# Interaction operands of a recommendation tower by DMA in runs of 39 fields, instead of picked by matmuls

## The chip, the cores and the metric

The kernel runs on one core of a Trainium2 chip. The metric is the device time of one execution in microseconds (us), median of three runs.

## The reference

2,048 rows; each looks up 39 fields of 16 numbers in 39 tables, `e[b, f, d]`. Two interaction layers follow, then a tower of three dense layers:

```python
x = x_emb                                   # e, (B, 39, 16)
for W in (W0, W1):                          # (128, 39*39), (128, 128*39)
    inter = (x[:, :, None, :] * x_emb[:, None, :, :]).reshape(B, last * F, D)
    x = jnp.einsum('bid,hi->bhd', inter, W)
    outs.append(x.sum(axis=-1))
...
h = jnp.concatenate([z, dense_ctx], axis=1) # 256 + 16
h = jnp.maximum(h @ W_top1 + b_top1, 0.0)   # 512
h = jnp.maximum(h @ W_top2 + b_top2, 0.0)   # 256
y = h @ W_top3
```

## The kernel before

A tile is 128 rows, there are 16; two tiles are a pair, and share the dense layers. A tile has four blocks of 32 rows; a block's 32 rows x 16 numbers are 512 columns. Everything between the engines is ordered by semaphores and by the order in which each engine's program is written; a loop body covers a pair (8 blocks), in slots of half a block, and `stage` says how many slots a step lags.

*Lookup.* 14 of the tables are small (1,000 rows). Seven of these are looked up by matmuls of one-hot columns (VectorE `compare` L542, TensorE `look_up` L674), the other 32 by indirect DMAs of GpSimd, 128 runs of 64 bytes each (L352). ScalarE and VectorE split the embedding into three bf16 parts, and TensorE turns it (L682) into `embT`, fields by columns.

*First layer.* It needs the products of all 741 pairs of fields and the 39 squares. Five lists of 128 fields (`OPERANDS`) are such that lists 0 and 1 times lists 2, 3 and 4 have each pair once: six chunks of 128 products. TensorE picks an operand by a matmul with a 0/1 matrix, `choose` (L709), into a ring of two double banks of PSUM. ScalarE keeps operands 0 and 1 in `opA`; VectorE multiplies in place, two chunks at once (L603, 1,024 columns), ScalarE rounds the product to `hi`, VectorE subtracts for `lo` (L614), and TensorE adds three matmuls of 512 columns per chunk to `px` (L724, L725, L728). The next pick into a bank waits for its `lo`. The squares go alongside (L719).

*Second layer.* As a Gram product: `x1` is turned (L823), the block's embedding is got in rows by four products with `match` (L826, `erow`), eight DMAs of SP place it on the diagonal of `diag` (L320), and `correlate` (L737) makes for each row its 128 x 40 matrix in `mid`, in two halves, which ScalarE copies to `gram`. The 40th column is ones and gives the sum over d. Then `second` (L753) adds 39 matmuls of 128 columns per tile; each fp32 matmul is two instructions.

*Dense layers.* Per pair: 28 matmuls (L854, L856), relu on ScalarE (L514, L515), h1l on VectorE (L662), 24 matmuls (L868), relu, 2 matmuls (L875).

Of the kernel before, what the change touches and what calls it, by code (L numbers as in the profile page):

```python
# [940 lines left out]
```

## Time and profile before

| | |
|---|---|
| median of 3 runs | 890.95 us (889.25 to 891.42) |
| the profiled execution | 888.96 us |
| its span, first to last instruction | 887.1 us |
| mean granted clock of TensorE | 0.987 of 2.4 GHz |
| busy: TensorE, VectorE, ScalarE, GpSimd | 772.7, 635.5, 586.4, 485.8 us |

Busy time is the union of an engine's instructions. Matmuls overlap in the array, so a TensorE that is busy may still do little in that time: the start of one matmul to the start of the next is its price, not its duration. "Idle before" is the time in which an engine stood still ahead of a group, with what ended it; PEld is TensorE's loading of weights.

### The profile page before, as it was taken

How to read it: one execution, taken by the hardware profiler on the slowest of the kernel's cores; microseconds unless marked ns; L12 is line 12 of the kernel's file. 1: busy time of each engine (PE TensorE's matmuls, PEld its weight loads, DVE VectorE, ACT ScalarE, POOL GpSimd, SP SyncE). 2: the span in 40 equal slices, each digit the busy share in tenths (PEclk: the TensorE clock that was granted, in tenths of full speed). 3: DMA queues.
4: the chain of work that ended last, by engine and by line, in shares of the span. 5: the costliest groups of instructions: out<-in, count | busy, mean ns of one | idle time of the engine just before them, and what ended most of it. 6: DMA issues, size and time to landing. Idle time of an engine off the chain costs nothing.

```text
span 887.1 us, 16988 instructions
## 1 busy us (share of the span) xinstructions
PE 772.7 (87%) x6032; PEld 608.0 (69%) x6032; DVE 635.5 (72%) x701; ACT 586.4 (66%) x901; POOL 485.8 (55%) x502
## 2 busy tenths in 40 slices
PE   0247777899999999999999999999999999999997
PEld 0225555677777777777777777777777777778777
DVE  2767677688776877778777778778777778777720
ACT  1445667576767768676777768676767768676842
POOL 6877776574737567475737566475737576000000
PEclk9999898999999999999999999999999999999999
DMA  8501111110101111110101111110101111000000
GB/s 174 169 8 21 16 23 13 22 16 12 24 12 24 12 21 14 18 17 11 22 12 24 12 22 12 22 14 11 22 12 24 13 22 12 9 9 9 8 9 2
DMA packets 63713, 20.59 MB, mean 23 GB/s; under 512 B 51917, under 2 KB 62507, under 8 KB 63474
## 3 DMA queue, kind: packets, MB, share of 16 engines
q1 hardware_dynamic: 47746, 16.07, 8.0%
q0 software_dynamic: 15936, 4.11, 5.8%
q8 instruction: 19, 0.31, 0.1%
q14 instruction: 12, 0.10, 0.0%
HBM read 14.87 MB, written 0.01 MB: 17 GB/s over the span
## 4 chain that ended last, share of the span: by engine, by line
PE 52%; DVE 21%; ACT 12%; issue 10%; POOL 3%; DMA 1%; SPq 0%; ACTq 0%; DVEq 0%; POOLq 0%
PE acc L753 9%; DVE ring L603 8%; PE ring L709 7%; PE px L724 6%; PE mid L737 6%; PE px L725 6%; PE px L728 6%; DVE lo L614 6%; ACT hi L366 5%; DVE onehot L542 5%; POOL emb L352 3%; PE acc L868 3%; ACT parts L366 2%; PE mid L823 2%; PE mid L682 2%
## 5 line engine op out<-in xcount | busy, mean ns | idle before, releaser
L352 POOL DMA_INDIRECT emb<-in_tbl,idx x498 | 485.6, 975 | 265.1 <-issue 196.5
L603 DVE TENSOR_TENSOR ring<-ring,opA 128x1024 f32<-128x1024 f32 x192 | 229.8, 1226 | 100.1 <-PE ring L709 93.7
L366 ACT ACTIVATE hi<-ring 128x1024 fp32r<-128x1024 f32 x192 | 196.7, 1025 | 136.2 <-DVE ring L603 103.4
L614 DVE TENSOR_TENSOR lo<-ring,hi 128x1024 fp32r<-128x1024 f32 x192 | 229.3, 1221 | 24.9 <-ACT hi L366 21.5
L724 PE MATMUL px<-hi,w0h 128*128 128x512 f32 x384 | 176.0, 458 | 0.0
L709 PE MATMUL ring<-embT,c 117*128 117x512 bf16 x320 | 116.4, 398 | 47.0 <-DVE lo L614 38.7
L753 PE MATMUL acc<-gram,w1T 128*128 128x128 f32 x1170 | 155.2, 284 | 0.0
L725 PE MATMUL px<-hi,w0l 128*128 128x512 f32 x384 | 153.9, 401 | 0.0
L753 PEld LDWEIGHTS acc<-gram,w1T 128*128 128x128 f32 x1170 | 138.7, 193 | 8.1 <-issue 8.1
L366 ACT ACTIVATE gram<-mid 128x640 f32<-128x640 f32 x128 | 90.4, 706 | 63.7 <-PE mid L737 62.6
L728 PE MATMUL px<-lo,w0h 128*128 128x512 f32 x384 | 121.0, 397 | 0.0
L737 PE MATMUL mid<-diag,xT 64*128 64x160 f32 x1024 | 104.2, 321 | 8.8 <-ACT gram L366 5.8
L737 PEld LDWEIGHTS mid<-diag,xT 64*128 64x128 f32 x1024 | 74.1, 186 | 50.5 <-issue 38.6
L709 PEld LDWEIGHTS ring<-embT,c 117*128 117x128 bf16 x320 | 27.6, 98 | 90.6 <-DVE lo L614 50.1
L724 PEld LDWEIGHTS px<-hi,w0h 128*128 128x128 f32 x384 | 74.4, 194 | 18.1 <-issue 1.1
L728 PEld LDWEIGHTS px<-lo,w0h 128*128 128x128 f32 x384 | 73.8, 192 | 17.1
L725 PEld LDWEIGHTS px<-hi,w0l 128*128 128x128 f32 x384 | 74.2, 193 | 14.7
L366 ACT ACTIVATE opA<-ring 128x1024 f32<-128x1024 f32 x64 | 66.0, 1031 | 27.2 <-PE ring L709 26.2
L542 DVE TENSOR_SCALAR onehot<-idb,c 125x896 bf16<-125x896 f16 x144 | 54.0, 448 | 4.8 <-DMA c<-in_c 4.5
L674 PE MATMUL mid<-tparts,onehot 125*128 125x48 bf16 x896 | 27.1, 187 | 27.4 <-DVE tparts L572 27.4
L674 PEld LDWEIGHTS mid<-tparts,onehot 125*128 125x128 bf16 x896 | 26.8, 99 | 29.5 <-DVE tparts L572 27.4
L612 DVE TENSOR_TENSOR sq<-ring,sq 32x512 fp32r<-32x512 f32 x64 | 44.1, 689 | 2.0
(100 smaller groups left out, 808.1 us busy)
## 6 DMA issues: line engine op xcount, KB each, us to landing
diag<-erow SPq DMA_DIRECT2D x512, 10.0 KB
emb<-in_tbl,idx POOLq DMA_INDIRECT x498
idb<-in_idsT SPq DMA_DIRECT2D x14, 218.8 KB
w1T<-in_W1T SPq DMA_DIRECT2D x1, 2496.0 KB, 12.0
idb<-in_idsT SPq DMA_DIRECT2D x2, 437.5 KB
gram<-in_tabs SPq DMA_DIRECT2D x1, 875.0 KB
gram<-in_denseT SPq DMA_DIRECT2D x1, 640.0 KB, 21.6
gram<-in_W_top SPq DMA_DIRECT2D x1, 512.0 KB, 12.5
```

The source lines that it names most:

```text
L352: pool.indirect_dma_start(out=emb[:, n, f - LOOK, :], out_offset=None, in_=tables[f], in_offset=bass.IndirectOffsetOnAxis(ap=idx[:, n, f:f ...
L366: return act.activation(dst, src, ACT.Copy)
L542: op = dve.tensor_scalar(onehot[0:KT, c, 0:len(fields) * TB], idb[0:KT, at], numb[0:KT, c:c + 1], None, ALU.is_equal)
L603: dve.tensor_tensor(ring[e % 2][:, :, :], ring[e % 2][:, 1:2, :].broadcast_to([P, 2, COLS]), opA[:, k % 2, :, :], ALU.mult).then_inc(produ ...
L614: op = dve.tensor_tensor(lo[:, e - 1, :, :], ring[e % 2][:, :, :], hi[:, e - 1, :, :].bitcast(F32), ALU.subtract)
L674: op = pe.matmul(mid[:, half, n * D * PARTS:(n + 1) * D * PARTS], onehot[0:KT, c, n * TB:(n + 1) * TB], tparts[g][0][:, n, c, :, :].rearra ...
L709: op = pe.matmul(ring[e % 2][:, a, :], pick[0:KP, e + a, :], cols, start=True, stop=True)
L724: pe.matmul(px[:, :], w0h[:, c, :], hi[:, e - 1, a, :], start=False, stop=False)
L725: pe.matmul(px[:, :], w0l[:, c, :], hi[:, e - 1, a, :], start=False, stop=False)
L728: op = pe.matmul(px[:, :], w0h[:, c, :], lo[:, e - 1, a, :], start=False, stop=(c == CH - 1))
L737: op = pe.matmul(mid[:, a, i * HALF:(i + 1) * HALF], xT[rows, kg % 2, g, :], diag[rows, kg % 2, g, b, :], start=True, stop=True)
L753: op = pe.matmul(bank(it, t % 2)[:, 0:TB], w1T[:, j, :], gram[:, t % 2, j, :], start=(j == 0), stop=(j == F - 1))
```

## The change

- `OPERANDS` now consists of runs of consecutive fields: each list is three runs of 39 (cyclic) and one of 11. The embedding stays fp32. Once a tile is gathered and looked up, SP writes it field by field into a DRAM scratch `eT` (`put_fields`: 39 fields, and 37 of them once more so that no run wraps), and loads the five operands of two blocks at a time from there, 20 DMAs (`load_ops`), into `ops`, double-buffered by halves of a tile. `choose`, `opA`, the split into parts and the turning of the embedding go.
- Products: 512 columns each, SBUF times SBUF into a ring of three single banks; `hi` and `lo` of block k+1 are made while TensorE convolves block k. All 39 squares are in one matmul.
- The looked-up fields (8 now, 31 gathered) are summed from their three parts by one reduction on VectorE (`keep_looked`), which TensorE's correlation of that period waits for.
- `diag` is made by ScalarE from four transposes of `ops`, by copies scaled with a 0/1 column (`own`), four per block; the eight DMAs go. `correlate` does a block in one go over three banks, and ScalarE copies it in two pieces.
- The loop goes by periods of one block. The dense layers' pieces stand before (`tower(0)`) and behind (`tower(1)`) the correlation.

```diff
+RUNS = [(0, 0, 0, 10), (16, 31, 34, 29), (37, 25, 7, 0), (1, 36, 26, 20), (20, 9, 11, 19)]
+LENGTHS = (F, F, F, REST)
+OPERANDS = [[(first + i) % F for first, n in zip(runs, LENGTHS) for i in range(n)] for runs in RUNS]
+WRAP = max(first + n for runs in RUNS for first, n in zip(runs, LENGTHS)) - F
...
+OUT1 = {(6, 0): (0, 0, 6), (6, 1): (0, 6, 13), (7, 0): (0, 13, 19), (7, 1): (0, 19, 26), (8, 0): (0, 26, 32), (8, 1): (0, 32, F),
+        (9, 0): (1, 0, 6), (9, 1): (1, 6, 13), (10, 0): (1, 13, 19), (10, 1): (1, 19, 26), (11, 0): (1, 26, 32), (11, 1): (1, 32, F)}
+OUT0_AT, Z1_AT = (5, 9), (8, 11)
+L1_AT, L2_AT, L3_AT = (12, 12), 13, 13
...
-                        sp.dma_start(diag[at, k % 2, :, b, :], erow[at, k % 2, :, :]).then_inc(diag_in[k % 2], 16)
...
+            def put_fields(it, t):
+                n = t % 2
+                wait(sp, look_kept, lookups(it, t + 1))
+                wait(sp, gathered[n], landed(it, n, t))
+                for b in range(2):
+                    wait(sp, early_in[b], count(it, PAIR * RUNS_EARLY, RUNS_EARLY * (t - 1)))
+                    wait(sp, late_in[b], count(it, PAIR * RUNS_LATE, RUNS_LATE * (t - 1)))
+                for at, m in ((0, F), (F, WRAP)):
+                    sp.dma_start(eT[n, at:at + m, :].rearrange("f (b d) -> b f d", d=D), emb[:, n, 0:m, :]).then_inc(eT_in[n], 16)
...
+            def load_ops(it, h):
+                n, b = h // HALVES % 2, h % 2
+                wait(sp, eT_in[n], count(it, 32, 32 * (h // HALVES // 2 + 1)))
+                wait(sp, product, count(it, CH * PB, CH * HB * (h - 1)))
+                wait(sp, sq_hi, count(it, PB, HB * (h - 1)))
+                wait(sp, turned, count(it, PB, HB * (h - 1)))
+                at = slice(h % HALVES * HB * COLS, (h % HALVES + 1) * HB * COLS)
+                for m in (2, 0, 1, 3, 4):
+                    r = 0
+                    for first, rows in zip(RUNS[m], LENGTHS):
+                        sp.dma_start(ops[r:r + rows, b, m, :], eT[n, first:first + rows, at]).then_inc(early_in[b] if m < EARLY else late_in[b], 16)
+                        r += rows
...
-                copy(parts[:, :, 0, f0:F], emb[:, n, f0 - LOOK:G, :].rearrange("p f d -> p d f")).then_inc(top_ready, 1)
...
-                    copy(opA[:, k % 2, :, :], ring[0][:, :, :]).then_inc(opA_ready, 1)
-                    act.activation(sq[0:KS, :], ring[0][0:KS, 0, :], ACT.Square)
...
-                    copy(hi[:, e - 1, :, :], ring[e % 2][:, :, :]).then_inc(hi_ready, 1)
...
+                act.activation(sq[0:KS, :], ops[0:KS, b, 0, columns(k)], ACT.Square)
+                act.activation(sqt[0:F, :], ops[0:F, b, 0, columns(k)], ACT.Square).then_inc(sq_hi, 1)
...
+            def high(it, k, c):
+                wait(act, product, count(it, CH * PB, CH * k + c + 1))
+                wait(act, layer0, count(it, PIECES * PB, PIECES * (k - 1) + c + 2))
+                copy(hi[:, c, :], ring[c % RING][:, :]).then_inc(hi_ready, 1)
...
+                if more:
+                    high(it, nxt, 0)
+                    high(it, nxt, 1)
...
+                if more:
+                    high(it, nxt, 2)
+                    square(it, nxt)
...
+                mlp, s = of_pair(it, p, L1_AT[1] + 1)
+                if mlp:
+                    first_relu(s, 1)
+                if there or done:
+                    wait(act, turned, count(it, PB, p + 1))
+                if done:
+                    copy(xT[:, :, :], mid[:, 0, :].rearrange("p (g h) -> p g h", h=H)).then_inc(xT_ready, 1)
...
+                    src = mid[:, 1, 0:GROUPS * J].rearrange("p (g j) -> p g j", j=J)[:, :, 0:F]
+                    for b in range(QB):
+                        op = act.activation(diag[:, k % 2, :, b, 0:F], src, ACT.Copy, scale=own[:, b:b + 1])
+                    op.then_inc(diag_ready, 1)
+                if more:
+                    high(it, nxt, 3)
+                if there:
+                    wait(act, layer0, count(it, PIECES * PB, PIECES * (k + 1)))
+                    copy(x1[:, :], px[:, :]).then_inc(x1_ready, 1)
+                if more:
+                    high(it, nxt, 4)
+                    high(it, nxt, 5)
+                mlp, s = of_pair(it, p, L1_AT[0])
+                if mlp:
+                    first_relu(s, 0)
...
+                    src = mid[:, 0:2, 0:n * J].rearrange("p a (b j) -> p j a b", j=J)
+                    dst = gram[:, (kx // BLOCKS) % 2, :, b0:b0 + 2 * n].rearrange("p j (a b) -> p j a b", a=2)
+                    copy(dst, src)
+                    src = mid[:, 2, 0:2 * QB * J].rearrange("p (b j) -> p j b", j=J)
+                    copy(gram[:, (kx // BLOCKS) % 2, :, b0 + 2 * n:b0 + BB], src).then_inc(gram_kept, 1)
...
+                dve.tensor_reduce(emb[:, t % 2, span[0]:span[-1] + 1, :].rearrange("p f d -> p (f d)"),
+                                  mid[:, 2, 0:len(span) * D * PARTS].rearrange("p (x a) -> p x a", a=PARTS),
+                                  mybir.AxisListType.X, ALU.add).then_inc(look_kept, 1)
...
-                    dve.tensor_tensor(ring[e % 2][:, :, :], ring[e % 2][:, 1:2, :].broadcast_to([P, 2, COLS]),
-                                      opA[:, k % 2, :, :], ALU.mult).then_inc(product, 1)
...
+                dve.tensor_tensor(ring[c % RING][:, :], ops[:, b, n, columns(k)], ops[:, b, m, columns(k)], ALU.mult).then_inc(product, 1)
...
+            def low(it, k, c):
+                wait(dve, hi_ready, count(it, CH * PB, CH * k + c + 1))
+                dve.tensor_tensor(lo[:, c, :], ring[c % RING][:, :], hi[:, c, :].bitcast(F32), ALU.subtract).then_inc(lo_ready, 1)
...
+            def make(it, k, c, more):
+                low(it, k, c)
+                if c + 2 < CH:
+                    multiply(it, k, c + 2)
+                elif more:
+                    multiply(it, k + 1, c + 2 - CH)
...
+                        if mlp and c == (5, 3)[half]:
+                            wait(dve, h1_hi, count(it, 2, 2 * s + half + 1))
+                            m = slice(2 * half, 2 * half + 2)
+                            dve.tensor_tensor(h1l[:, m, :], acc[:, :].rearrange("p (m b) -> p m b", b=ROWS2),
+                                              h1h[:, m, :].bitcast(F32), ALU.subtract).then_inc(h1_lo, 1)
...
-                        op = pe.matmul(ring[e % 2][:, a, :], pick[0:KP, e + a, :], cols, start=True, stop=True)
...
+                def convolve(c):
+                    wait(pe, lo_ready, count(it, CH * PB, CH * k + c + 1))
+                    pe.matmul(px[:, :], w0h[:, c, :], hi[:, c, :], start=False, stop=False)
+                    pe.matmul(px[:, :], w0l[:, c, :], hi[:, c, :], start=False, stop=False)
+                    pe.matmul(px[:, :], w0h[:, c, :], lo[:, c, :], start=False, stop=(c == CH - 1)).then_inc(layer0, 1)
...
+                        for g in range(GROUPS):
+                            op = pe.transpose(mid[:, 0, g * H:(g + 1) * H], x1[:, g * P:(g + 1) * P], id32)
...
+                            op = pe.transpose(mid[:, 1, g * J:g * J + F], ops[0:F, b, 0, c0:c0 + P], id32[0:F, 0:F])
+                    op.then_inc(turned, 1)
...
+                    places = [[(g, 0, g) for g in range(FULL)] + [(FULL, 2, 0)],
+                              [(FULL, 2, 1)] + [(g, 1, g) for g in range(FULL)]]
...
+                            if (a, bank) == (0, 2):
+                                wait(pe, third_bank, count(it, PB, j + 1))
+                            op = pe.matmul(mid[:, bank, at * QB * J:(at + 1) * QB * J], xT[rows, g, :],
+                                           diag[rows, j % 2, g, :, :], start=True, stop=True)
...
+                    wait(pe, h1_lo, count(it, 2, 2 * s + 2))
...
+                    convolve_squares()
+                    for c in range(CH // 2):
+                        convolve(c)
+                if there or done:
+                    turn()
+                look, t = ahead(it, p, 2)
+                if look:
+                    look_up(it, t, 0)
...
+                tower(0)
+                    wait(pe, diag_ready, count(it, PB, kx + 1 + there))
+                    if look:
+                        wait(pe, look_kept, lookups(it, t) + 1)
```


The order in which instructions stand changes on every engine. SP, in the middle of a pair; before (`diag`, `erow`, ids and one-hot sources):

```order
L320 DMA diag<-erow 16x4x40 [waits erow_ready]
L320 DMA diag<-erow 16x4x40 x7
L281 ISA [waits gathered0]
L281 DMA idx<-in_ids 128x39
```

and after, from the load of a tile's second half through the put of the tile after next (rows of the same kind left out in the middle):

```order
L316 DMA ops<-eT 39x1024 [waits sq_hi,turned,product,eT_in0]
L316 DMA ops<-eT 39x1024 x2
L316 DMA ops<-eT 11x1024
...
L303 DMA eT<-emb 128x39x16 [waits late_in0,early_in1,early_in0,late_in1,gathered1,look_kept]
L303 DMA eT<-emb 128x37x16
L276 DMA idx<-in_ids 128x39
L316 DMA ops<-eT 39x1024 [waits sq_hi,turned,product,eT_in1]
```

A load now stands behind the put on the same queue and waits for it (`eT_in`). VectorE, a block's worth; before:

```order
L603 TENSOR_TENSOR ring<-ring,opA 128x1024 [waits picked] x2
L614 TENSOR_TENSOR lo<-ring,hi 128x1024 [waits layer0,hi_ready] x2
L603 TENSOR_TENSOR ring<-ring,opA 128x1024 [waits opA_ready,picked]
L612 TENSOR_TENSOR sq<-ring,sq 32x512 [waits layer0,hi_ready]
L614 TENSOR_TENSOR lo<-ring,hi 128x1024 [waits layer0,hi_ready]
```

and after, in the period of the second dense layer (`h1l` of its second half stands behind `lo` 3):

```order
L562 TENSOR_TENSOR sq<-sqt,sq 39x512 [waits sq_hi]
L558 TENSOR_TENSOR lo<-ring,hi 128x512 [waits hi_ready]
L553 TENSOR_TENSOR ring<-ops 128x512 [waits lo_ready]
L532 TENSOR_SCALAR onehot<-idb,c 125x1024 x2
L637 TENSOR_TENSOR h1l<-acc,h1h 128x512 [waits h1_hi]
```

No wait for a pick is left; products and subtractions alternate. ScalarE in the same period; after:

```order
L454 ACTIVATE h1h<-acc,bt 128x256 [waits l1_done]
L455 ACTIVATE acc<-acc,bt 128x256
L454 ACTIVATE h1h<-acc,bt 128x256
L455 ACTIVATE acc<-acc,bt 128x256
L394 ACTIVATE xT<-mid 128x512 [waits turned]
L468 ACTIVATE diag<-mid,c 128x4x39 x4
```

Behind these stands the rounding `high` 3, which VectorE's `lo` 3 waits for.

## Rows read from the trace of the kernel before

**Rows 1.** The page: span, busy time, make-up of the chain that ended last.

```profile
span 887.1 us, 16988 instructions
...
PE 772.7 (87%) x6032; PEld 608.0 (69%) x6032; DVE 635.5 (72%) x701; ACT 586.4 (66%) x901; POOL 485.8 (55%) x502
...
PE 52%; DVE 21%; ACT 12%; issue 10%; POOL 3%; DMA 1%; SPq 0%; ACTq 0%; DVEq 0%; POOLq 0%
```

**Rows 2.** Waits: who waited for what; us in total, times, longest.

```profile
ACT hi L366 <- DVE ring L603: 103.4, 79, 5.4
DVE ring L603 <- PE ring L709: 93.7, 52, 7.1
```

**Rows 3.** Line L719, square matmuls: duration ns min/median/max, first and last start.

```profile
L719 PE MATMUL px<-sq,wsq x64: 466/582/934, 56.1 to 843.9; 96*128 96x512 f32 x64
```

**Rows 4.** The chain from 400 to 440 us: start, us, what.

```profile
403.54 0.44 PE mid L823 x4
...
406.61 0.23 PE px L725
...
426.30 0.74 PE mid L737 x8
```

**Rows 5.** Timeline of TensorE: start, us, engine, line, what, count.

```profile
420.29 1.58 PE L674 MATMUL mid<-tparts,onehot 125*128 125x48 bf16 x56
...
865.26 8.87 PE L753 MATMUL px<-gram,w1T 128*128 128x128 f32 x78
874.92 0.36 PE L854 MATMUL acc<-o0h,wt1h 128*128 128x256 f32 x1 [0.78 <-DVE z1l L655]
...
878.21 0.28 PE L856 MATMUL px<-denseT,wt1d 80*128 80x256 f32 x1
```

**Rows 6.** Groups by line and form: count, busy us, mean ns, idle before.

```profile
L603 DVE TENSOR_TENSOR ring<-ring,opA 128x1024 f32<-128x1024 f32 x192 | 229.8, 1226 | 100.1 <-PE ring L709 93.7 <-ACT opA L366 6.2 <-issue 0.2
...
L366 ACT ACTIVATE gram<-mid 128x640 f32<-128x640 f32 x128 | 90.4, 706 | 63.7 <-PE mid L737 62.6 <-issue 0.4
...
L366 ACT ACTIVATE xT<-mid 128x512 f32<-128x512 f32 x64 | 38.7, 605 | 0.0
...
L366 ACT ACTIVATE erow<-mid 128x156 f32<-128x156 f32 x64 | 18.9, 295 | 5.3 <-PE mid L826 5.3
...
L662 DVE TENSOR_TENSOR h1l<-acc,h1h 128x512 fp32r<-128x512 f32 x15 | 10.4, 692 | 17.7 <-ACT acc L515 17.7
...
L574 DVE TENSOR_TENSOR gram<-gram 128x768 f32<-128x768 f32 x1 | 0.9, 937 | 0.0
```

**Rows 7.** DMA: the gathers' queue; windows (engines, PEclk, DMA share, GB/s); SP's issues.

```profile
q0 software_dynamic: 15936, 4.11, 5.8%
...
38.00:42.00 4.00, 0.00 (x0) 0.00 (x0) 3.49 (x4) 2.21 (x2) 3.39 (x3) 1.00 0.96 379
750.00:800.00 50.00, 47.46 (x374) 37.50 (x373) 40.14 (x45) 35.76 (x55) 0.94 (x1) 1.00 0.05 8
...
703.14 5.05 SPq L320 DMA_DIRECT2D diag<-erow  x8
...
754.25 50.60 SPq L320 DMA_DIRECT2D diag<-erow  x37
```

**Rows 8.** Timeline of GpSimd: the second gather and the 25th.

```profile
4.70 0.94 POOL L352 DMA_INDIRECT emb<-in_tbl,idx  x1 [0.30 <-issue]
...
36.62 0.94 POOL L352 DMA_INDIRECT emb<-in_tbl,idx  x1 [0.30 <-issue]
```

**Rows 9.** Timeline of VectorE and ScalarE between 411 and 423 us.

```profile
411.67 2.98 DVE L542 TENSOR_SCALAR onehot<-idb,c 125x896 bf16<-125x896 f16 x8
...
414.57 2.36 DVE L603 TENSOR_TENSOR ring<-ring,opA 128x1024 f32<-128x1024 f32 x2
...
420.58 1.23 DVE L603 TENSOR_TENSOR ring<-ring,opA 128x1024 f32<-128x1024 f32 x1 [1.27 <-PE ring L709]
...
421.93 1.03 ACT L366 ACTIVATE hi<-ring 128x1024 fp32r<-128x1024 f32 x1 [1.05 <-DVE ring L603]
```

More of the change, by code:

```diff
@@ L69, in pairs @@
 def pairs():
-    seen = set((i, i) for i in range(SQ))
+    seen = set((i, i) for i in range(F))
     out = []
@@ L121, in ahead, with periods @@
-def ahead(it, q, at, late):
-    there, t = stage(it, q, at - SLOTS, SLOTS)
-    if isinstance(it, int) and 0 < it * PAIR + t <= len(late):
-        at = late[it * PAIR + t - 1]
-    return there and q % SLOTS == at, t
+def periods(eng, emit, loop=True):
+    for p in range(PB):
+        emit(0, p)
+    if loop:
+        with eng.Fori(1, ITERS - 1, 1) as it:
+            for p in range(PB):
+                emit(it, p)
+    for it in range(ITERS - 1 if loop else 1, ITERS + 1):
+        for p in range(PB if it < ITERS else TAIL):
+            emit(it, p)
@@ L131, in build, with stage, of_pair, ahead @@
+def stage(it, p, lag):
+    return not isinstance(it, int) or 0 <= it * PB + p - lag < NB, p - lag
+def of_pair(it, p, at):
+    return p == at % PB and (not isinstance(it, int) or 0 <= it - at // PB < ITERS), -(at // PB)
+def ahead(it, p, at):
+    t = p // BLOCKS + 2
+    return p % BLOCKS == at and (not isinstance(it, int) or it * PAIR + t < TILES), t
 def build(nc, dram, tables, out):
     ROWS2 = PAIR * TB
-    S = sum(t.shape[0] == SMALL for t in tables)
-    G = F - LOOK
-    assert all(t.shape[0] == SMALL for t in tables[:S]) and LOOK <= S <= 2 * LOOK
@@ L141, in build, with landed @@
+    def landed(it, n, tile):
+        return count(it, 16 * (F - LOOK), 16 * (F - LOOK) * (tile // 2 + 1)) - 16 * (S - LOOK)
     with ExitStack() as ctx:
@@ L338, in slot @@
                     sp.dma_start(dst, y[:, :]).then_inc(stored, 16)
-            slots(sp, slot)
+            periods(sp, period, loop=False)
             sp.wait_ge(stored, 16 * ITERS)
@@ L563, in _, with compare @@
-            dve.memset(diag[:, :, :, :, :], 0.0).then_inc(zeroed, 1)
-            dve.memset(erow[:, :, :, F:J], 1.0).then_inc(ones_set, 1)
+            def compare(it, t, g, chunks):
+                span = in_groups(it, t)[g]
+                if chunks[0] == 0:
+                    wait(dve, idb_in, 16 * (lookups(it, t) + g + 1))
+                    wait(dve, looked, lookups(it, t) + g)
+                n = len(span) * TB
+                for c in chunks:
+                    op = dve.tensor_scalar(onehot[0:KT, c, 0:n], idb[0:KT, 0:n], numb[0:KT, c:c + 1], None, ALU.is_equal)
+                if chunks[-1] == C - 1:
+                    op.then_inc(hot, 1)
@@ L567, in _ @@
+            compare(0, 0, 0, range(C))
             for g, (part, at) in enumerate(tparts):
@@ L665, in _ @@
-            slots(dve, slot)
+            lows = slice(P // 2, KS)
+            dve.wait_ge(wsq_high, 1)
+            dve.tensor_tensor(wsq[lows, :], raw["wsq"][lows, :], wsq[lows, :].bitcast(F32), ALU.subtract).then_inc(wsq_low, 1)
+            compare(0, 1, 0, range(C))
+            keep_looked(0, 1, 0)
+            multiply(0, 0, 0)
+            multiply(0, 0, 1)
+            def make(it, k, c, more):
[4 more added lines that the diff above has]
+                    multiply(it, k + 1, c + 2 - CH)
@@ L667, in _, with look_up @@
+            periods(dve, period)
         @block.tensor
         def _(pe):
-            def look_up(it, t, g, fields, half):
+            def look_up(it, t, g):
                 wait(pe, hot, lookups(it, t) + g + 1)
-                for n, f in enumerate(fields):
+                wait(pe, look_kept, lookups(it, t) + g)
+                for n in range(len(in_groups(it, t)[g])):
                     for c in range(C):
-                        op = pe.matmul(mid[:, half, n * D * PARTS:(n + 1) * D * PARTS], onehot[0:KT, c, n * TB:(n + 1) * TB],
+                        op = pe.matmul(mid[:, 2, n * D * PARTS:(n + 1) * D * PARTS], onehot[0:KT, c, n * TB:(n + 1) * TB],
@@ L899 @@
     small = [t for t in tables if t.shape[0] == SMALL]
-    ids = x["ids"].reshape(B // (2 * GB), 2, 2, GB // 2, F).transpose(0, 2, 1, 3, 4).reshape(B, F)[:, order]
+    rows = [row_of(g, a, b) for g in range(GROUPS) for a in range(2) for b in range(QB)]
+    ids = x["ids"].reshape(B // BB, BB, F)[:, rows].reshape(B, F)[:, order]
     give("ids", ids)
```

849 lines of the change are left out of this document (338 added, 511 removed), and 5 rows, old and new, of the table OPERANDS.

## The prediction

> **What bounds the kernel now.** I read the page first, for the busy shares and the make-up of the chain [rows 1]. TensorE is busy 87% of the span, but only 52% of the chain that ended last is TensorE; VectorE has 21%, ScalarE 12%, and 10% is "issue". So no single engine is the bound: the work passes from engine to engine. The waits say where [rows 2]: VectorE waited 93.7 us for the picks of L709, and ScalarE 103.4 for VectorE's product. That is one ring of two double banks: pick, multiply, round, subtract, pick again. The first and last start of the 64 square matmuls (L719) give the pace [rows 3]: (843.9 - 56.1)/63 = 12.5 us per block; the span ends 43 us after the last. The profiled execution took 888.96 us beside a span of 887.1, and the median of the runs is 2.0 above it (890.95).
>
> **TensorE after the change, per block.** The chain's own rows price the pieces without pipeline latency [rows 4]: 0.23 us for one 512-column matmul of the convolution, 0.44 for four transposes of `x1`, 0.74 for eight instructions of the correlation.
> - Convolution: 19 matmuls x 0.23 = 4.4 us, as before.
> - Transposes: 0.44 as before, and four new ones of `ops` in place of four products with `match`; no row has them. They load 39 x 128 weights where those of `x1` load 128 x 128, so I bound them by 0.2 (half) and 0.44 and take the latter: 0.9 together.
> - Correlation: 16 instructions in one go, 2 x 0.74 less one tail: 1.3 (1.1 to 1.5).
> - Second layer: 78 instructions in 8.87 us per tile [rows 5]: 2.2 per block.
> - Lookup: 64 instead of 56, of which 56 took 1.58 us: 1.8 per tile, 0.45 per block.
> - Dense layers: 28 matmuls from 874.92 to 878.21, 0.12 each [rows 5]; with 24 more and the third layer 6.7 us per pair, 0.85 per block.
> Sum 10.1 us. Removed are five picks (5 x 0.23 = 1.15 us) and the turning of a tile's embedding.
>
> **ScalarE and VectorE.** They lose nothing. Per block VectorE did three products and three subtractions of 1,024 columns, 1,226 ns each by L603, and one for the squares of 512, 692 ns as L662: 8.0 us. Now it does thirteen of 512. The 128x768 sum with both sources in SBUF took 937 ns (L574), which lies on the line between 692 at 512 and 1,226 at 1,024, so the source makes no difference and all thirteen cost 0.69: 9.0 us [rows 6]. Two in a row took 2.36 us, not 2.45 [rows 9], so 0.60 each at best: 7.8. One-hot: eight of 896 columns in 2.98 us [rows 9], so 3.4 per tile, 0.85 per block; small pieces 0.5. VectorE: 9.2 to 10.3. ScalarE: six roundings, two squares, `xT` and `x1` at 0.605, four masked copies at 0.295 (`erow` is 128x156 too), and Gram 0.97 + 0.44 from the line through 605 ns at 512 and 706 at 640 columns [rows 6]: 8.6, with the dense layers 9.5 at most. Both lie under TensorE. What changes is that they now make block k+1 in `hi` and `lo` while TensorE convolves block k, so TensorE waits for no pick.
>
> **Where TensorE waits instead.** I laid one period out from these prices; times run from the square matmul.
> - Ordinary: correlation is reached at 7.0; ScalarE needs `high` 2, squares, `xT`, four copies and has `diag` at about 6. No wait, but under 1 us of slack.
> - Dense layer 1: second half stands behind h1l, which stands behind relu, which stands behind `high` 5. First half ends at 7.2, `high` 5 at 8.4, four relus of 256 columns (0.40 each by the same line) at 10.0, VectorE ends its two last products at 10.25, h1l at 10.95. TensorE is free at 8.4: 2.6 us lost.
> - Dense layer 2: TensorE would start at 5.5. Its h1l stands in VectorE's program behind low 3, which waits for `high` 3, which ScalarE issues after relu, `xT` and four copies: ready at 10.4. 4.9 us lost. The last two order excerpts show this place.
> - Lookup: the correlation also waits for `keep_looked`, behind low 3 and after the one-hot period: about 1 us once per pair.
> 8.5 us per eight blocks is 1.1 per block. Beside it stand sequencer gaps: "issue" is 10% of the old chain, 1.4 us per block, and there is one register read per `lo_ready` now. Between 0 and 1.4 I take 0.5, since three matmuls (0.7 us) cover each. Period: 10.1 + 1.1 + 0.5 = 11.7 us.
>
> **Transfers.** Diag DMAs go (8 per block, 5.1 us of SP). New is `put_fields`: (39 + 37) x 128 = 9,728 runs of 64 bytes into DRAM per tile, 608 per DMA engine, and all loads of a tile's operands wait for it. No row shows a small write to DRAM. Below: the gathers' reads; 4.11 MB in runs of 64 bytes is four to each of the 15,936 packets, which took 5.8% of 16 engines' span, so 52 ns a packet, 13 ns a run: P = 8 us. Above: a whole packet's 52 ns for each run: P = 31. Between: from 750 to 800 us mostly diag runs of 160 bytes, SBUF to SBUF, about 33 of the 37 DMAs of that row, 64 runs each, in 5% of 16 x 50 us: 19 ns, P = 12 [rows 7]. A write to DRAM is nearer that, somewhat dearer: P = 15.
> The Trainium skill ("DMA: Bandwidth & Descriptors", Specifications) says that below 512 bytes an engine does a read-modify-write, which speaks for the upper end; by it the sum would be that of the second rival below.
> The loads are 2.62 MB per half tile in 20 DMAs. At 0.96 share 379 GB/s moved (38 to 42 us), so 7 us for the bytes; SP issued eight DMAs in 5.05 us, so 20 take 12.6 at that price. The ends are 7 and 13; I take 10, and 8 until the twelve early ones are in.
> By the same page ("Why a DMA increments its semaphore by 16 and not by 1") a DMA runs on the largest number up to 16 that divides both slowest dimensions, so 13 engines for 39 rows. By that page the 7 us of the bytes would be 8.6 on 13 of 16 engines, which is still inside 7 to 13, and no row shows which engines a DMA used.
> The odd half is requested at 2.5 us into period 3 of a tile, then the put, then the even half. The latter is needed near the end of period 6: 3T + 11 + 2 + P + 8 <= 6T + 8.6, so P up to 22 us is hidden at T = 11.7. SP's own sum per tile is 2 x 10 + P + 4 = 39 of 47 us.
> SP issues in order: while it waits for a tile's gathers and lookup ahead of the put (second order excerpt), the loads, ids and one-hot sources behind it stand still, and VectorE's L553 would be who waits. The put is asked for 3 periods ahead of its first load's use, so this is free unless the gathers are late. POOL: 31 gathers at 1.25 us (0.94 and 0.30 of issue [rows 8]) are 39 of 47 us per tile, hidden too; a gather now waits for the put of two tiles earlier, done some 8 periods before.
>
> **Start and end.** The first tile's 25th gather ended at 37.6 us, and would at 35 at an even 1.25 [rows 8]; I take it as landed by 37. Then come P + 2, 8 for the loads, and 6.5 until six pieces are under way: TensorE starts at 53.5 + P, against 56.1. Tile 1's put waits for a lookup that stands in period 1 (16 us later), so it ends at 71 + 2P, and period 4 starts at 85.5 + 2P = 115 us. Before, it was 56 + 50 = 106. Then 60 periods: 702. After the last, the second layer's tile (8.9), correlation and the dense layers, where relu and h1l lie bare twice: 30 (28 matmuls 3.3, 24 of 0.12 2.9, relu and h1l 2 x 2.3, the rest 10). Span 115 + 702 + 30 = 847; with 1.9 around it and part of the 2.0 to the median, 850.
>
> **Rivals.**
> 1. TensorE alone: the two dense waits are filled and gaps hidden. 115 + 60 x 10.1 + 30 = 751, and 3 for the step to the median: 754. For it: VectorE and ScalarE have 1 to 2 us of slack in ordinary periods. Against: the h1l order is written in the program. 12%.
> 2. The put bounds, the case on the other side. At 52 ns a run P = 31 us, past the 22 that are hidden; SP's tile is then 20 + 31 + 4 = 55 us. Start 85.5 + 62 = 148, 15 tiles x 55 = 825, end 30: 1,003. By 475.5 + 17 P it takes over from P = 22 and loses to the old kernel from P = 24. For it: nothing in the trace shows such writes to be as cheap as reads. Against: the 52 ns are those of packets of four runs. 23%.
> 3. The handoff between VectorE and ScalarE bounds: half-size pieces at 0.69 without overlap, each with 0.12 us from product to rounding (in the old ring L603 ends at 421.81 and the rounding starts at 421.93 [rows 9]). 10.3 + 12 x 0.12 = 11.7, and with the four or five waits of VectorE for `high` 3, which stands behind ScalarE's squares and copies, some 0.9 more, 12.6 per block: 115 + 756 + 30 and 3, so 904. For it: ScalarE's 103.4 us of waiting for L603 [rows 2] sit at this handoff. Against: a product is made two pieces ahead, 1.2 us for a rounding of 0.6. 12%.
> My forecast (waits at the dense layers, put hidden) has 53%, with a range of its own of 800 to 890: period 11.0 to 12.2, P 12 to 18.
>
> **How the numbers follow.** A measurement of this kernel tells 0.3%, 2.7 us. The forecast case is faster nearly whole (0.50), rival 1 wholly (0.12), a tenth of the others (0.07, P just above 22): 0.69. Within 0.3%: 0.04. Slower: 0.27. The range goes from 765, a little above rival 1, to 960, short of rival 2's upper end.
>
> **What would show it.** `eT<-emb` about 15 us from issue to landing, and no wait of VectorE at L553 for a DMA after block 4; if that wait returns every fourth block, rival 2. Square matmuls 11.7 us apart. TensorE waiting for h1l about 2.6 and 4.9 us per pair; if neither, rival 1. VectorE over 90% busy with TensorE waiting at L692 for `lo`: rival 3. First convolution near 68 us. The forecast is wrong above all if P is.

## The result and the profile after

The changed kernel takes 876.41 us (median of 4 runs, 874.48 to 878.86) beside 891.18 for the kernel before (4 runs, 889.25 to 893.88): ratio 0.9851 [0.9827, 0.9875], 14.8 us gained. The forecast was 850, a gain of 41: right in direction, inside the range, and almost three times too large a gain. Medians, ranges and ratios are those of fast executions; one execution here was in the slower state (909.13 us, of the kernel with a third DMA) and is left out. The profiled execution has a span of 872.6 us at a mean granted clock of 0.951, against 0.987 before.

The page after (span; granted clock in 40 slices; busy time; make-up of the chain), which answers to [rows 1]:

```profile
span 872.6 us, 16735 instructions
...
PE 704.9 (81%) x5568; PEld 602.1 (69%) x5568; DVE 606.8 (70%) x1061; ACT 545.0 (62%) x1163; POOL 498.1 (57%) x488
...
PEclk9999969999899998999799999999899989998899
...
PE 47%; DVE 20%; ACT 12%; issue 10%; DMA 5%; POOL 3%; SPq 2%; ACTq 0%; DVEq 0%; POOLq 0%
```

TensorE has 68 us less to do, and its share of the chain fell. New is the row of the clock: it dips below 9 again and again, all along the run, where dense layers stand. The pace, as in [rows 3] (the square matmuls' first and last start):

```profile
L687 PE MATMUL px<-sq,wsq x64: 392/477/793, 69.2 to 831.7; 117*128 117x512 f32 x64
```

The first comes at 69.2 (forecast 68.5, by luck: see the start below), the last 40.9 us before the end of the span (41.7). Within a pair the eight starts lie 9.8, 9.7, 13.2, 9.8, 14.4, 18.9, 11.8 and 9.8 us apart, 96.3 to 97.4 in sum, where 8 x 11.7 = 93.6 was forecast. The 13.2 holds a lookup, 14.4 the second half of dense layer 1, 18.9 dense layer 2.

TensorE's waits in one pair, 361.7 to 458.2 us (us, times, longest); where [rows 2] had a ring between TensorE and VectorE, h1l now stands first:

```profile
PE acc L768 <- DVE h1l L637: 5.2, 1, 5.2
PE acc L757 <- DVE h1l L637: 2.7, 1, 2.7
PE mid L720 <- DVE emb L541: 1.8, 2, 1.5
```

The place of the largest, on VectorE and TensorE (timeline: start, us, what, idle before it):

```profile
329.48 0.69 DVE L558 TENSOR_TENSOR lo<-ring,hi 128x512 fp32r<-128x512 f32 x1 [1.47 <-ACT hi L394]
...
331.48 0.68 DVE L637 TENSOR_TENSOR h1l<-acc,h1h 128x512 fp32r<-128x512 f32 x1
...
332.21 0.58 PE L768 MATMUL acc<-h1h,wt2h 128*128 128x256 f32 x1 [5.55 <-DVE h1l L637]
...
332.59 0.42 PE L768 MATMUL acc<-h1h,wt2l 128*128 128x256 f32 x1
```

The order is the one forecast: h1l stands behind low 3 (329.48), which waits for `high` 3. Then read the starts, not the durations: the matmuls of dense layer 2 lie 0.21 us apart (after 0.38 for the first two), where those of 256 columns in [rows 5] lay 0.12 apart. The windows give the reason (us; PE, PEld, DVE, ACT, POOL busy; PEclk; DMA share; GB/s): an ordinary block, the 14 matmuls behind the 2.75 us wait, the 24 behind the 5.55 us wait.

```profile
299.00:309.00 10.00, 10.00 (x72) 8.61 (x71) 8.88 (x15) 7.91 (x17) 7.87 (x8) 1.00 0.72 166
...
318.00:321.00 3.00, 2.97 (x14) 2.97 (x15) 0.00 (x0) 0.27 (x1) 2.19 (x3) 0.50 1.17 78
...
332.20:337.50 5.30, 5.29 (x24) 5.20 (x24) 3.96 (x8) 0.00 (x0) 4.08 (x5) 0.50 0.87 196
```

A granted clock of 0.50 is the lower of the two levels, 1.2 GHz. The Trainium skill ("TensorE: Matmul & The Clock Gate", Part 1, The HAM clock gate) says that the clock has only two levels, 1.2 and 2.4 GHz, and that at the lower one matmuls of N columns start N/1.2 GHz apart; for 256 columns that is 213 ns, an estimate from it. The trace agrees with 0.21.

This pair is one of the dearest. The same wait of 2.75 us stands ahead of the 14 matmuls in six pairs (3.05 in the seventh), and from the first of them to the last it is 1.99 to 2.94 us, where the same 14 take 1.65 in kernels below that have a clock of 1.00 there; for the 24 it is 4.12 to 5.08, where they take 2.86 at 1.00. A pair loses 2.2 to 3.5 us by it, the seven in the loop 19.4 together. In the pair from 361.7 the clock is still whole when the wait ends, and falls while TensorE works:

```profile
415.43 0.39 PE L757 MATMUL acc<-o0h,wt1h 128*128 128x256 f32 x1 [2.75 <-DVE h1l L637]
...
416.49 0.28 PE L757 MATMUL acc<-o0h,wt1l 128*128 128x256 f32 x1
416.61 0.37 PE L757 MATMUL acc<-o0l,wt1h 128*128 128x256 f32 x1
...
417.21 0.42 PE L757 MATMUL acc<-z1l,wt1h 128*128 128x256 f32 x1
```

There the squares and the first convolution matmuls behind it also start 0.43 us apart instead of 0.23, until 420.15, which is 1.1 us more. At the very end, behind waits of 2.36 us, the 14 and the 24 run 0.12 apart at 1.00 throughout.

The put and the loads, as SP issued them in the middle of the run, and the rows of the page on landing:

```profile
266.43 8.23 SPq L303 DMA_DIRECT2D eT<-emb  x2
...
280.88 8.12 SPq L316 DMA_DIRECT2D ops<-eT  x20
...
eT<-emb SPq DMA_DIRECT2D x16, 312.0 KB, 10.7
eT<-emb SPq DMA_DIRECT2D x16, 296.0 KB, 13.6
```

From the put's issue to the first load that waits for it: 280.88 - 266.43 = 14.45 us (forecast 15), or 14.45 x 16 / 9,728 = 24 ns a run and engine. The fourteen puts from the third tile on take 13.6 to 16.1. And the start:

```profile
40.80 3.27 SPq L303 DMA_DIRECT2D eT<-emb  x2
...
49.61 8.01 SPq L316 DMA_DIRECT2D ops<-eT  x20
...
58.07 8.53 SPq L316 DMA_DIRECT2D ops<-eT  x20
...
83.49 0.43 SPq L342 DMA_DIRECT2D w1T<-in_W1T  x1
85.85 9.81 SPq L303 DMA_DIRECT2D eT<-emb  x2
...
102.41 8.37 SPq L316 DMA_DIRECT2D ops<-eT  x20
```

The first put goes out at 40.80 where the forecast had 37, takes 8.8 us to its first load instead of 17 (P + 2), and from there to the first square matmul it is 19.6 us instead of 14.5: the three differences cancel to 0.7, so that 69.2 against 68.5 is luck. Tile 1's put goes out at 85.85, behind the lookup of period 1, where the forecast had it (71 + P = 86); what follows is later. VectorE stands at L553 for the operands twice, and then TensorE for the diagonal, which ScalarE makes only after squares of the same late operands:

```profile
112.68 0.70 DVE L553 TENSOR_TENSOR ring<-ops 128x512 f32<-128x512 f32 x1 [10.01 <-DMA ops<-eT]
...
117.99 0.70 DVE L553 TENSOR_TENSOR ring<-ops 128x512 f32<-128x512 f32 x1 [1.97 <-DMA ops<-eT]
...
122.08 2.50 PE L720 MATMUL mid<-diag,xT 64*128 64x160 f32 x16 [6.41 <-ACT diag L468]
```

Period 4 starts at 124.5 us, not at 115. TensorE's granted clock is 0.52 from 112.5 to 124.5, so that the 16 of the last row take 2.50 us, where at 102.22 they took 1.36. Later than 118 us VectorE never waits for a transfer at L553: of its four waits, 40.0 us in all, the last is the one at 117.99.

### The profile page after: what moved, and what is told of

The parts are those of the page before. It is cut to its first block, busy times and chain, and to the rows that moved or that the text cites. A ratio compares the mean times of both kernels' runs of the same rounds, so it can differ in the third digit from the quotient of the medians.

```text
span 872.6 us, 16735 instructions
## 1 busy us (share of the span) xinstructions
PE 704.9 (81%) x5568; PEld 602.1 (69%) x5568; DVE 606.8 (70%) x1061; ACT 545.0 (62%) x1163; POOL 498.1 (57%) x488
## 3 DMA queue, kind: packets, MB, share of 16 engines
q1 hardware_dynamic: 192508, 105.04, 58.6%
## 4 chain that ended last, share of the span: by engine, by line
PE 47%; DVE 20%; ACT 12%; issue 10%; DMA 5%; POOL 3%; SPq 2%; ACTq 0%; DVEq 0%; POOLq 0%
PE acc L738 13%; PE mid L720 7%; DVE ring L553 7%; DVE lo L558 7%; PE px L692 5%; PE px L693 5%; PE px L694 5%; PE acc L768 4%; ACT hi L394 4%; DVE onehot L532 4%; POOL emb L380 3%; ACT diag L468 3%; DMA eT<-emb 3%; PE acc L757 2%; DMA ops<-eT 2%
## 5 line engine op out<-in xcount | busy, mean ns | idle before, releaser
L558 DVE TENSOR_TENSOR lo<-ring,hi 128x512 fp32r<-128x512 f32 x384 | 262.6, 684 | 170.0 <-ACT hi L394 169.6
L394 ACT ACTIVATE hi<-ring 128x512 fp32r<-128x512 f32 x384 | 229.2, 599 | 178.8 <-DVE ring L553 102.9
L553 DVE TENSOR_TENSOR ring<-ops 128x512 f32<-128x512 f32 x384 | 264.2, 688 | 40.0 <-DMA ops<-eT 40.0
L692 PE MATMUL px<-hi,w0h 128*128 128x512 f32 x384 | 160.9, 419 | 5.6 <-DVE lo L558 5.6
L738 PEld LDWEIGHTS acc<-gram,w1T 128*128 128x128 f32 x1248 | 149.6, 191 | 12.2 <-issue 8.7
L694 PE MATMUL px<-lo,w0h 128*128 128x512 f32 x384 | 152.2, 396 | 0.0
L394 ACT ACTIVATE gram<-mid 128x960 f32<-128x960 f32 (+1 forms) x128 | 83.2, 707 | 27.0 <-PE mid L720 27.0
L692 PEld LDWEIGHTS px<-hi,w0h 128*128 128x128 f32 x384 | 74.5, 194 | 19.9 <-DVE lo L558 6.0
L468 ACT ACTIVATE diag<-mid,c 128x156 f32<-128x156 f32 x256 | 77.4, 384 | 0.0
L532 DVE TENSOR_SCALAR onehot<-idb,c 125x1024 bf16<-125x1024 f16 (+1 forms) x144 | 61.7, 473 | 4.0 <-DMA idb<-in_idsT 4.0
L687 PE MATMUL px<-sq,wsq 117*128 117x512 f32 x64 | 32.0, 501 | 35.9 <-DVE sq L562 35.2
L401 ACT ACTIVATE sq<-ops 117x512 fp32r<-117x512 f32 x64 | 39.9, 623 | 31.6 <-DMA ops<-eT 31.6
L768 PE MATMUL acc<-h1h,wt2h 128*128 128x256 f32 x64 | 25.5, 399 | 39.5 <-DVE h1l L637 39.5
## 6 DMA issues: line engine op xcount, KB each, us to landing
eT<-emb SPq DMA_DIRECT2D x16, 296.0 KB, 13.6
```

The costliest lines, as they stand in the source:

```text
L394: return act.activation(dst, src, ACT.Copy)
L468: op = act.activation(diag[:, k % 2, :, b, 0:F], src, ACT.Copy, scale=own[:, b:b + 1])
L532: op = dve.tensor_scalar(onehot[0:KT, c, 0:n], idb[0:KT, 0:n], numb[0:KT, c:c + 1], None, ALU.is_equal)
L553: dve.tensor_tensor(ring[c % RING][:, :], ops[:, b, n, columns(k)], ops[:, b, m, columns(k)], ALU.mult).then_inc(product, 1)
L558: dve.tensor_tensor(lo[:, c, :], ring[c % RING][:, :], hi[:, c, :].bitcast(F32), ALU.subtract).then_inc(lo_ready, 1)
L692: pe.matmul(px[:, :], w0h[:, c, :], hi[:, c, :], start=False, stop=False)
```

## Experiments

Two theories were set up. *Clock*: what the forecast lacks per pair is the half clock behind the two waits at h1l, 24 x 0.093 = 2.2 and 14 x 0.093 = 1.3 us (the sizes of the dearest pair). *Transfers*: the put or the loads crowd something in every tile. Each ratio below is to the kernel before on the same chip (its medians there 888.87 to 889.84).

**h1l of dense layer 2 one piece earlier on VectorE.**

```diff
-                        if mlp and c == (5, 3)[half]:
+                        if mlp and c == (5, 2)[half]:
```

> The subtraction h1l of the second half of dense layer 1 stands behind piece 2 of VectorE's block instead of behind piece 3; nothing else moves. Theory (the new kernel loses its gain where TensorE waits for h1l, 5.6 us at dense layer 2 and 2.8 at layer 1 per pair, and in the half clock after these waits): h1l no longer waits behind the rounding of piece 3, about 3 us earlier per pair, 8 pairs, 24 us off: 850 to 856 us; the wait at L768 falls from 5.6 to about 2.5 us. Rival (the pace is set by the loop of products and roundings between VectorE and ScalarE, and h1l only fills its slack): under 5 us off, 871 to 877.

Measured: 836.46 us (834.86 to 842.04), 0.9395 [0.9377, 0.9413]; 40 us less, where 20 to 26 were expected. Waits of TensorE in its pair from 353.6 to 444.6 us, and windows of the 14 and of the 24 matmuls:

```profile
PE acc L757 <- DVE h1l L637: 2.8, 1, 2.8
...
PE acc L768 <- DVE h1l L637: 1.4, 1, 1.4
```

```profile
316.40:319.50 3.10, 3.07 (x14) 3.07 (x15) 0.00 (x0) 0.27 (x1) 2.19 (x3) 0.50 1.35 93
326.50:329.50 3.00, 2.97 (x24) 2.92 (x24) 2.17 (x5) 2.59 (x8) 2.39 (x3) 1.00 0.98 192
```

Behind the wait that is now 0.9 to 1.5 us the clock is whole in all seven pairs; behind the untouched 2.8 us it is half in this pair and whole in one other (the 14 take 1.7 to 2.95 us, 6.2 over the whole clock in all). So the edit took 4 us of stall and 1.3 to 2.2 of clock from each pair: the period that was 18.0 to 19.0 is 12.3 or 13.1, and a pair 89.6 to 91.8.

**Twenty matmuls nobody reads, ahead of dense layer 2.** They fill the wait and leave h1l where it was.

```diff
                     if now and place == 0:
+                        for _ in range(20):
+                            pe.matmul(mid[:, 2, :], w0h[:, 0, :], wt2h[:, 0:2, :].rearrange("p a c -> p (a c)"), start=True, stop=True)
                         second_dense(s)
```

> Twenty more matmuls of 512 columns, whose result nobody reads, stand ahead of dense layer 2, in the time in which TensorE waits for h1l. Theory (the 24 matmuls of layer 2 start at 0.21 us instead of 0.12 because the granted clock fell to 1.2 GHz while TensorE waited): they start at 0.12 us again, the rows show a granted clock of 1.00 there, 2.2 us off per pair, 858 to 862 us. Rival (they are slow because of what they read, or because DMA traffic takes the memory's ports): they stay at 0.21, 875 to 880 us.

Measured: 864.61 us (860.22 to 866.95), 0.9726 [0.97, 0.9751]; its pairs take 93.5 to 95.1 us. The timeline of TensorE there:

```profile
325.76 4.69 PE L790 MATMUL mid<-wt2h,w0h 128*128 128x512 f32 x20
331.44 0.39 PE L768 MATMUL acc<-h1h,wt2h 128*128 128x256 f32 x1 [0.98 <-DVE h1l L637]
331.66 0.28 PE L768 MATMUL acc<-h1h,wt2l 128*128 128x256 f32 x1
```

TensorE does more work and still waits for the same h1l (4.69 us of filling and 0.98 of waiting, where it stood 5.55), yet the run is 11.8 us shorter: this is the clock, and the same operands are read as before. It is less than the 14 to 18 us expected. The 24 matmuls take 2.86 us in all seven pairs, which gives back the 12.9 us that they lost in the changed kernel and not 8 x 2.2.

**The same for dense layer 1, on top of the earlier h1l.**

```diff
                     if now:
+                        if place == 1 and there:
+                            wait(pe, x1_ready, count(it, PB, k + 1))
+                            for _ in range(10):
+                                pe.matmul(px[:, :], w0h[:, 0, :], wt2h[:, 0:2, :].rearrange("p a c -> p (a c)"), start=True, stop=True)
                         first_dense(s, place)
```

> The kernel with h1l of dense layer 2 ahead of low 2, and besides ten matmuls of 512 columns whose result nothing reads ahead of the second half of dense layer 1, where TensorE otherwise waits 2.75 us for h1l. Theory (the 14 matmuls behind that wait run 0.21 us apart instead of 0.12 because the engine stood still before them): they run 0.12 apart, 1.3 us per pair less, and the run is 8 to 12 us under the kernel without them (836). Rival (the half clock there is set by something else, for instance the stretch of the program): they stay 0.21 apart and the run is the same within 3 us, or slower by what the ten matmuls stick out of the wait.

Measured: 825.61 us (823.79 to 830.94), 0.9296 [0.9251, 0.9342]; 10.9 less than without the ten (expected 8 to 12). Its window of the 14 matmuls, and the first two:

```profile
312.70:314.50 1.80, 1.75 (x14) 1.75 (x15) 0.00 (x0) 0.28 (x1) 1.24 (x2) 1.00 1.53 98
```

```profile
312.75 0.38 PE L757 MATMUL acc<-o0h,wt1h 128*128 128x256 f32 x1 [0.26 <-DVE h1l L637]
312.97 0.28 PE L757 MATMUL acc<-o0h,wt1l 128*128 128x256 f32 x1
```

All seven pairs in the loop are so, and pairs take 89.6 to 90.1 us. The agreement with eight times 1.3 is in part luck: without the ten, the 14 had lost 6.2 us in all, the blocks behind them some more, and the two profiled executions differ by 5.8 us in the last pair alone.

**Tile 1's second lookup ahead of block 0.** `load_idb`, `compare`, `look_up` and `keep_looked` of it stand in the prologue and no longer in periods 0 and 1.

```diff
-            for t, g in ((0, 0), (0, 1), (1, 0)):
+            for t, g in ((0, 0), (0, 1), (1, 0), (1, 1)):
...
-                if isinstance(it, int) and it == 0 and p == 1:
-                    look_up(0, 1, 1)
```

> The second lookup of tile 1 is compared, looked up and kept ahead of block 0, while VectorE waits for its first operands, instead of in periods 0 and 1; the put of tile 1 then waits only for its gathers. Theory (the start is longer than forecast since that put stands behind the lookup of period 1): the put is issued at about 72 us instead of 85.9, block 4's wait for its operands (10 us) goes, 864 to 868 us. Rival (gathers or w1T's load hold that put): under 4 us off.

Measured: 867.19 us (866.66 to 869.81), 0.9754 [0.9735, 0.9773]. The put of tile 1 is issued at 82.57, not at 72, since SP waits 14.5 us for the tile's gathers ahead of it (the rival was right in that), and the first loads behind it follow at 93.93:

```profile
82.57 5.67 SPq L303 DMA_DIRECT2D eT<-emb  x2
...
93.93 8.39 SPq L316 DMA_DIRECT2D ops<-eT  x20
```

The put takes 11.4 us instead of 16.6, and period 4 starts at 117.0 instead of 124.5. So the start, too, is a term of its own.

**A third DMA in the put** (39 fields once more, to rows nobody reads): 14,720 runs per tile.

```diff
-                for at, m in ((0, F), (F, WRAP)):
+                for at, m in ((F + WRAP, F), (0, F), (F, WRAP)):
```

> A third DMA puts 39 fields of a tile once more into DRAM, in a place that nobody reads, ahead of the other two: 14,720 runs of 64 bytes per tile for 9,728. Theory (the put takes about 14 us and is hidden until it takes some 22): it takes about 21 us, the pairs after the start keep 96.5 us, and only the two puts of the start lengthen: 887 to 892 us. Rival (the transfers already set the pace in part of the periods): 7 us more per tile in the loop as well, over 950 us.

Measured: 902.17 us (895.46 to 908.68), 1.0102 [1.0056, 1.0147], slower than the 887 to 892 expected, far from the rival's 950. In the profiled execution (908.68) pairs take 99.0 to 101.9 us, and period 4 starts at 134.95. In the pair from 178.2 to 280.1:

```profile
182.30 10.70 SPq L303 DMA_DIRECT2D eT<-emb  x3
...
198.74 8.07 SPq L316 DMA_DIRECT2D ops<-eT  x20
206.85 0.33 SPq L292 DMA_DIRECT2D dense<-in_denseT  x1
...
223.25 12.66 SPq L303 DMA_DIRECT2D eT<-emb  x3
...
242.91 8.55 SPq L316 DMA_DIRECT2D ops<-eT  x20
```

```profile
ACT denseT L394 <- DMA dense<-in_denseT: 5.5, 1, 5.5
...
PE mid L720 <- ACT diag L468: 4.1, 1, 4.1
...
DVE ring L553 <- DMA ops<-eT: 1.5, 1, 1.5
```

The put is now 198.74 - 182.30 = 16.4 and 19.7 us, under the 22 that were to be hidden, and yet shows. The longest wait is for the small load of `dense`, issued at 206.85 behind the put and twenty operand loads: ScalarE stands 5.5 us at its copy, and the diagonal copies behind that make TensorE wait 4.1. It is so in all six whole pairs: ScalarE waits 2.7 to 5.5 us for `dense`, and TensorE each time 1.4 us less for the diagonal. The forecast had priced only L553, the operands' reader, which waits 1.5 us here.

**A smaller put, first attempt.** The second DMA's batch rows were to be cut from 128 to 8 after the first pair.

```diff
+                    r = TB if at == 0 or isinstance(it, int) else 8
-..., emb[:, n, 0:m, :]).then_inc(eT_in[n], 16)
+..., emb[0:r, n, 0:m, :]).then_inc(eT_in[n], 16)
```

> From the third tile on, the second copy of the put (37 fields, 4,736 runs of 64 bytes) is cut to the first 8 batch rows (296 runs); the wrapped fields of the other rows stay those of an earlier tile. Theory (the put with its two copies lies wholly behind the ordinary periods; only a third copy shows): pairs stay at 96 to 97.5 us and the run within 3 us of 876. Rival (the put already crowds the operand loads and gathers, as the 3 us per pair of a third copy suggest): pairs of 93 to 94 and 852 to 860.

SP's program is written out without a loop, so the condition always held and nothing was cut: the page shows 192,508 packets on SP's queue, as after the change. Its 874.55 us (872.59 to 874.86; 0.9826 [0.9804, 0.9849]) is the changed kernel once more and says only how well it repeats, 1.9 us.

**A smaller put.** `if at == 0 or it == 0 else 8` in that line.

> From the fifth tile on, the second copy of the put (37 fields, 4,736 runs of 64 bytes) is cut to the first 8 batch rows (296 runs); the wrapped fields of the other rows stay those of an earlier tile. Theory (the put with its two copies lies wholly behind the ordinary periods; only a third copy shows): pairs stay at 96 to 97.5 us and the run within 3 us of 876. Rival (the put already crowds the operand loads and gathers, as the 3 us per pair of a third copy suggest): pairs of 93 to 94 and 852 to 860.

Measured: 876.23 us (873.47 to 877.68), 0.9845 [0.9815, 0.9875]; pairs 96.3 to 97.8 us. The queue after the change and in this kernel (packets, MB, share):

```profile
q1 hardware_dynamic: 192508, 105.04, 58.6%
```

```profile
q1 hardware_dynamic: 139132, 101.63, 52.0%
```

This kernel leaves 4,440 of a tile's 9,728 runs out and computes with old values in the wrapped fields. 53,376 packets fewer, and no time: after the first four tiles the put as it stands is wholly hidden. With the third copy the transfers theory has its bounds: puts of 13.6 to 16.1 us cost nothing, puts of 16.4 to 19.7 some 3 us a pair.

**Dense layers moved.** The halves of dense layer 1 stand at the first place of two successive periods, their relus on ScalarE behind `high` 5 and their h1l behind low 5 of the same period.

```diff
-        (9, 0): (1, 0, 6), (9, 1): (1, 6, 13), (10, 0): (1, 13, 19), (10, 1): (1, 19, 26), (11, 0): (1, 26, 32), (11, 1): (1, 32, F)}
-OUT0_AT, Z1_AT = (5, 9), (8, 11)
-L1_AT, L2_AT, L3_AT = (12, 12), 13, 13
+        (9, 0): (1, 0, 10), (9, 1): (1, 10, 20), (10, 0): (1, 20, 30), (10, 1): (1, 30, F)}
+OUT0_AT, Z1_AT = (5, 9), (8, 10)
+L1_AT, L2_AT, L3_AT = (11, 12), 13, 13
...
-                        if mlp and c == (5, 3)[half]:
+                        if mlp and c == 5:
```

> Leaves nothing out. The dense layers' places in the periods of a pair are moved so that TensorE never comes to h1l before VectorE has written it: both halves of dense layer 1 at the first place of periods 11 and 12, their relus after `high` 5 and h1l after low 5 of the same period, dense layer 2 and 3 a period later; the out1 sums of tile 1 in two periods instead of three. Theory (the stalls at h1l and the half clock after them are all of what the two dense periods cost above their instructions): both waits are gone, the matmuls of dense layers 1 and 2 are 0.12 us apart, a pair takes 86 us (four ordinary periods of 9.8, lookup 13.2, and 33 for the three dense periods) and the run 785, between 775 and 800. Rival (TensorE only waits elsewhere, since VectorE and ScalarE have the same work and its extra instructions meet them in the same periods): a pair takes 90 to 92, as with the h1l of dense layer 2 ahead of low 2 alone, and the run 825 to 840.

Measured: 807.63 us (805.64 to 810.96), 0.9088 [0.9056, 0.912]; pairs 86.9 us, near the theory and not the rival, though the run is above the 775 to 800 expected: the first pair still takes 98.6 us, with the start's transfers in it, and only what follows shrank.

**Both: moved, and the early lookup.**

> Leaves nothing out. The kernel with the dense layers' places moved, and tile 1's second lookup ahead of block 0 besides. Theory: the start's 7.5 us and the stalls at h1l are independent, so this is 7 to 10 us under the kernel with moved places alone: about 776. Rival: with faster pairs the start's transfers are what the first periods wait for (the operands of tile 1 come later than its blocks are due), and no more than 3 us are gained.

Measured: 801.17 us (799.07 to 801.88), 0.9001 [0.8978, 0.9024], the fastest of all, 75 us under the changed kernel; the early lookup gives 6.5 of them, between theory and rival; the 776 expected rested on the 785 that did not come. The first pair takes 89.8, every other 86.9. Its clock row and the window of one pair, 335.4 to 422.4:

```profile
PEclk9999979999999999999999999999999999999998
```

```profile
335.40:422.40 87.00, 83.40 (x688) 71.06 (x686) 73.58 (x130) 66.12 (x146) 66.83 (x67) 1.00 0.78 148
```

TensorE is busy 83.4 of 87.0 us at full clock, with no wait at h1l. By its busy share it is now the bound; no run with less work for it was made.

**Comparisons for the one-hot earlier**, on top of that.

```diff
-                    if hot_ and c >= 2:
-                        compare(it, t, 0, range(2 * c - 4, 2 * c - 2))
+                    if hot_ and c < 4:
+                        compare(it, t, 0, range(2 * c, 2 * c + 2))
```

> Leaves nothing out. As the kernel with moved places and early lookup, with the one-hot comparisons of a later tile behind pieces 0 to 3 of their period instead of 2 to 5. Theory (the lookup period's excess of some 1.5 us over its instructions is TensorE's wait for the last comparison): lookup period 12 instead of 13.2, pair 1 to 2 us shorter, the run 8 to 18 us under the kernel without this edit. Rival (the comparisons crowd VectorE's first pieces, and TensorE waits for `lo` there instead): same within 3 us or slower.

Measured: 814.29 us (811.93 to 815.85), 0.9147 [0.9122, 0.9172]; 13 slower, against the theory. The lookup period stays at 12.7, the comparing period before it grows from 11.3 to 12.2 and a dense one from 13.0 to 14.4. Nor is it the rival's wait for `lo`. The dense period's 1.4 us is a wait of TensorE for the relu of dense layer 2, ahead of dense layer 3 (L771): 0.9 us in the pair from 335.4 without the edit, 2.3 in the pair from 342.4 with it. What holds the relu back, and the 0.9 of the comparing period, were not isolated.

## Why the prediction missed

By its steps:

- **Which engine waits where: right.** TensorE left the ring; its waits are at h1l and `keep_looked`, in the order written out: 2.75 and 5.2 to 5.6 us against 2.6 and 4.9 in six of the seven pairs, and 1.8 a pair against 1.
- **The clock behind those waits: the step that failed.** The dense matmuls were costed at 0.12 us, the row of a kernel in which TensorE did something else ahead of them [rows 5], although the same forecast put a stall of 2.6 and 4.9 us right there. They cost between 0.12 and 0.21, 2.2 to 3.5 us a pair and 19.4 over the seven pairs of the loop; the eighth, at the end, lost nothing. The miss of the span is 25.7. That the half clock costs this is shown by the two kernels with matmuls nobody reads. Why it comes for all of the matmuls in one pair and for the last five of the 14 in the next, behind the same 2.75 us, stays open.
- **Issue gaps: a little too dear.** Of the 96.5 us of the pair from 361.7, 9.7 are these waits and 3.3 the clock (2.2 in the dense matmuls, 1.1 in those behind the 14); 83.5 are left, where 8 x 10.1 and gaps of 4.0 gave 84.8. The pair in sum: 93.6 + 3.3 (clock) + 0.9 (waits, 9.7 against 8.8) - 1.3 = 96.5.
- **The start: mis-sized by 9.5 us.** The put of tile 1 went out when forecast; from it to the first load 16.6 us (P was 15), from that load to the first product 10.3 (8), from the product to period 4 11.8 (6.5), since the late operands come 5.3 us behind the early ones, the correlation waits behind them, and 1.1 us is the half clock. That is 1.6, 2.3 and 5.3, with 0.3 of rounding. The early lookup, with which the put goes out 3.3 us sooner and is done in 11.4, gave 7.5 back.
- **The put: right in size, 13.6 to 16.1 against 15, and hidden.** P was a choice between 8 and 31, so the size owes something to luck, and the first put took 8.8. The margin was wrong: 22 had been worked out from the operands' reader alone. The second rival (31 us, 1,003) did not come: a run of 64 bytes cost 24 ns of an engine's time. The Trainium skill ("DMA: Bandwidth & Descriptors", Specifications) has a read-modify-write below 512 bytes, which the prediction set beside that rival; no put here took more than the 16.6 us of tile 1.
- **VectorE and ScalarE: right.** L553 and L558 take 688 and 684 ns, `hi` 599; the masked copies last 384 ns each but overlap, so that 256 of them keep ScalarE busy for 77.4 us, 302 ns apiece against 295 [rows 6]:

```profile
L468 ACT ACTIVATE diag<-mid,c 128x156 f32<-128x156 f32 x256 | 77.4, 384 | 0.0
```

The whole: 847, 9.5 for the start, 59 x (11.99 - 11.70) = 17 for the periods, less 0.8 at the end, is 872.7; the span is 872.6. The 17 are 19.4 of clock in the dense matmuls and 4.4 of waits longer than forecast (69.3 for 64.9), less 6.9, of which 3.4 are a lookup that the last pair does not have. The first rival (TensorE alone, 754) did not come; with the order around h1l and the start mended the kernel goes that way, to 801, with 86.9 a pair against 8 x 10.1. Nor did the third (the handoff, 904): VectorE is busy 70%, and TensorE waits at L692 for `lo` 5.6 us in the whole run.

## What to carry to other kernels

A stall of TensorE can be dearer than its length: the matmuls behind stalls of 2.4 us and more cost up to twice their price here, so give them a range from the whole clock to the half, unless rows show one of them after a stall as long. Where a helper engine's program is written by hand, the place of one small instruction can be worth more than a large change of method: here one digit gave 40 us and the change itself 15. When a transfer is to be hidden, price every later request on the same queue and not only the one that it feeds.
